# TensorE's program without its opening wait for the tokens' transfer, in an eight-core attention and expert kernel

### Which function is being tuned?

```python
# x: 16 x 128 x 128 float32, ctx_1024: 16 x 77 x 128 float32
x = x + _L0_xattn_ref(_layernorm(x), ctx_1024, mask, W, b)          # one head
x = x + _L0_ffn_ref(_layernorm(x), ...)                              # 8 experts of 128, top 1
x = x + _L1_xattn_ref(_layernorm(x), ctx_1024, ctx_1024, ...)        # 16 heads of 64
x = x + _L1_ffn_ref(_layernorm(x), ...)                              # 8 experts of 512, top 2
x = x + _L2_xattn_ref(_layernorm(x), ctx_1024, ctx_1024, ...)        # one head
x = x + _L2_ffn_ref(_layernorm(x), ...)                              # low rank
x = x + _L3_xattn_ref(ctx_1024, _layernorm(x), mask, ...)            # 8 heads of 64
x = x + _L3_ffn_ref(_layernorm(x), ...)                              # self-attention, 8 experts of 512, top 1
```

```python
q = jnp.einsum('bqi,oi->bqo', query, W) + b
logits = jnp.einsum('bqd,bmd->bqm', q, memories) + (1.0 - mask) * NEG
out = jnp.einsum('bqm,bmd->bqd', softmax(logits), memories)
```

### What was edited?

TensorE's program no longer begins with a wait for the tokens' transfer. Its first wait is now the one of `KeysL0` for the constants. Each product that reads the tokens or the identity still waits for VectorE's `xn_ready`, which follows `in_x`.

```diff
@@ -1757,8 +1757,6 @@
 
         @block.tensor
         def _(pe):
-            pe.wait_ge(in_x, 16)
-
             def all_pe(name):
                 for stage in streams[name]:
                     yield from stage.pe(pe)
```

### What does the profiler show before the change?

The page is one execution under the profiler, slowest core; times in us unless marked ns, Lnnn a source line. Parts: engine busy times, 40 slices in busy tenths (PEclk is TensorE's granted clock), DMA queues, the critical chain, the costliest instruction groups (busy, mean ns, idle before and its releaser), DMA issues.

```text
span 183.2 us, 3785 instructions; the slowest of 8 cores (180.3 to 183.2 us)
## 1 busy us (share of the span) xinstructions
PE 162.0 (88%) x1380; PEld 143.4 (78%) x1380; DVE 105.5 (58%) x345; ACT 107.4 (59%) x333; POOL 29.2 (16%) x72
## 2 busy tenths in 40 slices
PE   0998897899889999999788799999779699999994
PEld 0977775678669999999675689788464579999994
DVE  0557498598798456122778745566798864221222
ACT  3065336686698636757645537683286956767570
POOL 1601003012335031000223110013211122000000
PEclk9999999999999999999999999999975999999999
DMA  5999999979920000000000000000000000000000
GB/s 144 256 235 253 285 342 345 353 268 330 390 100 4 0 2 4 0 0 4 0 0 5 0 0 0 5 0 2 4 0 0 0 4 0 4 2 0 0 4 29
DMA packets 2754, 15.44 MB, mean 84 GB/s; under 512 B 432, under 2 KB 1200, under 8 KB 1840
## 3 DMA queue, kind: packets, MB, share of 16 engines
q1 hardware_dynamic: 2592, 15.01, 25.6%
q10 hardware_dynamic: 144, 0.20, 0.3%
HBM read 15.07 MB, written 0.13 MB: 83 GB/s over the span
## 4 chain that ended last, share of the span: by engine, by line
PE 72%; DVE 10%; DMA 8%; ACT 4%; issue 2%; SPq 1%; POOL 1%; DVEq 0%
PE psum L496 17%; PE psum L482 16%; DMA l_w<-in_l 8%; PE psum L901 3%; PE psum L1188 3%; PE psum L1394 2%; PE psum L1210 2%; PE psum L1237 2%; PE psum L733 2%; PE psum L889 2%; PE psum L723 2%; PE psum L1403 1%; PE psum L895 1%; DVE small L568 1%; PE psum L266 1%
## 5 line engine op out<-in xcount | busy, mean ns | idle before, releaser
L555 ACT ACTIVATE ebuf<-psum,small 128x128 f32<-128x128 f32 x144 | 40.4, 380 | 15.8 <-PE psum L482 15.8
L496 PE MATMUL psum<-f_w,ebuf 128*128 128x128 f32 x288 | 37.9, 276 | 0.9 <-ACT cwT L541 0.9
L482 PE MATMUL psum<-xnT,f_w 128*128 128x128 f32 x288 | 37.4, 277 | 0.0
L496 PEld LDWEIGHTS psum<-f_w,ebuf 128*128 128x128 f32 x288 | 34.8, 192 | 1.5 <-issue 1.5
L482 PEld LDWEIGHTS psum<-xnT,f_w 128*128 128x128 f32 x288 | 34.6, 192 | 0.3 <-issue 0.2
L568 DVE SCALAR_TENSOR_TENSOR small<-psum,cw,small 128x128 f32<-128x128 f32 x32 | 11.0, 350 | 14.7 <-PE psum L496 14.0
L252 POOL TENSOR_TENSOR rstd<-ve,mhalf 128x1 f32<-128x1 f32 x18 | 9.9, 549 | 59.8 <-DVE ve L238 48.5
L568 DVE SCALAR_TENSOR_TENSOR moe<-psum,cw,moe 128x128 f32<-128x128 f32 x16 | 5.4, 350 | 9.7 <-PE psum L496 9.5
L396 PE MATMUL psum<-once 128*128 128x128 f32 x34 | 6.3, 341 | 4.7 <-DMA small<-in_small 4.7
L396 PEld LDWEIGHTS psum<-once 128*128 128x128 f32 x34 | 5.6, 249 | 4.7 <-DMA small<-in_small 4.7
L266 PE MATMUL psum<-small,xn 128*128 128x128 f32 x14 | 4.0, 295 | 5.6 <-DVE xn L247 5.6
(11 more groups left out here) (232 smaller groups left out, 325.3 us busy)
## 6 DMA issues: line engine op xcount, KB each, us to landing
f_w<-in_f SPq DMA_DIRECT2D x4, 2048.0 KB, 35.4
l_w<-in_l SPq DMA_DIRECT2D x4, 512.0 KB, 13.9
small<-in_small SPq DMA_DIRECT2D x1, 1458.5 KB, 19.9
f_w<-in_f SPq DMA_DIRECT2D x1, 1024.0 KB, 10.1
l_w<-in_l SPq DMA_DIRECT2D x1, 1024.0 KB, 22.7
rows<-in_rows SPq DMA_DIRECT2D x1, 320.0 KB, 15.6
small<-in_small SPq DMA_DIRECT2D x1, 216.0 KB, 4.7
small<-in_small ACTq DMA_DIRECT2D x1, 192.0 KB, 3.9
```

Of the source, the lines that this page charges most:

```text
L482: ins = pe.matmul(s.hidden(k), s.w1(k // M.fc, k % M.fc), tok(xnT, s.t), start=True, stop=True)
L496: ins = pe.matmul(s.y_at(e), s.h_at(e, c), s.w2(e, c), start=(c == 0), stop=(c == M.fc - 1))
L555: act.activation(s.h_at(k // M.fc, k % M.fc), s.hidden(k), M.func, bias=W(M.b1)[:, k:k + 1]).then_inc(hT_ready[t], 1)
```

### What were the times without the change?

| | before |
|---|---|
| time, median of 3 runs | 185.01 us (184.77 to 185.41) |
| time of the profiled execution | 185.11 us |
| its span, slowest core (cores: 180.3 to 183.2) | 183.2 us |
| PE busy, share of the span | 162.0 us, 88% |
| ScalarE, VectorE busy | 107.4 us (59%), 105.5 us (58%) |
| tokens and identity, 192 KB, issue to landing | 3.9 us |
| context and first weights, 149.5 KB, issue to landing | 3.7 us |
| `l1` transfers of 512 KB (4), median, issue to landing | 13.9 us |
| share of PE in the chain that ended last | 72% |

### Did it help?

The edit cost 0.72% of the run time.

The changed kernel takes 186.5 us (median of 11 runs, 184.72 to 187.87) against 185.06 us (11 runs, 183.78 to 185.82) of the kernel before: ratio 1.0072, 95% interval 1.0045 to 1.0099. It is slower by about 1.3 us. The ratio leaves out one run of the changed kernel, of 187.87 us, because it is over 1.5% above the fastest. The profiled execution took 186.5 us; its slowest core, core 4, has a span of 184.6 us (before: 183.2 us on core 3). PE's busy time rose from 162.0 to 163.8 us, although the work is the same.

A forecast was written before the change was run, and what follows sets the result against it. The slowest core was taken as held by PE's order, then by the value weights' transfer; the roughly 2.1 us lead becomes idle time there, sum 0, with 0.2 us allowed: 184.8 us, between 183.4 and 186.7 us.

The forecast's parts named there:

- The early start: At PE's start: constant products move to about 1.1 to 4.5 us, first attention and expert products come about 2.1 us earlier.
- The limit that it named, VectorE's norms: At the bias after the context's products: only 2.1 us earlier, about 7.0 us, as VectorE is in norms until 7.01 us.
- The transfer swallows the gain: At core 3's wait for the value weights: landing stays at 18.64 us, idle time grows from 0.98 to about 3.1 us.
- the 0.2 us allowed for another core being the last: Over the whole kernel: 0.2 us allowed because the core held last may differ between executions.
- The sum of 0 on this core: On core 3, at the value weights' wait: the earlier start becomes idle time, so the net gain is 0.
- The likeliest case: Whole kernel: 184.8 us, the lead lost at the value weights' wait; within 0.3% given 0.42.
- the rival: At the value weights' wait: longer pause lowers TensorE's clock to 1.2 GHz, about 1.7 us later, 186.7 us; slower given 0.26.

### Why was the prediction wrong?

The prediction was no change: 184.8 us as the likeliest, 0.42 for within 0.3% and 0.26 for slower. Measured was 186.5 us against 185.06, a ratio of 1.0072. The measured time lies inside the stated range of 183.4 to 186.7 us, but the main forecast had the wrong outcome.

**Main cause.** TensorE reaches the wait for the value weights about 2 us earlier, the last of them land when they did (18.66 us against 18.64), and in the pause so made, or shortly behind it, the granted TensorE clock falls from 1.00 (2.4 GHz) to 0.50 (1.2 GHz). On the slowest core the pause grew to 3.62 us, and the fixed piece of work behind it, from the first value product to the first folding product, took 6.47 us instead of 4.20 us. What moves the end of that piece moves the end of the kernel: with the wait for the value weights left out in both kernels, dropping the opening wait brought it 2.05 us earlier in the mean of the cores and the time came out 2.5 us shorter. With nine constant products put into the pause of the changed kernel the clock stayed at 1.00 on all cores, that piece took 4.1 to 4.2 us everywhere, and the time was that of the kernel before in eight runs (ratio 0.9995, interval 0.9959 to 1.0032); two further runs took 186.83 and 186.94 us, so it is not shown that all of the loss came back.

**The early start: right.** The prediction put the constant products at 1.1 to 4.5 us and the first expert products 2.1 us earlier. They ran from 1.08 to 4.44 us, and on the core that became the slowest the expert products came 2.1 us earlier (15.15 to 13.01 us). The limit that it named, VectorE's norms, held as well: on that core they ended at 6.72 us, and the product that reads the second sequence's tokens began at 6.78 us. The context's products came at 4.18 to 4.34 us, not at 4.7. On two cores the key weights then held TensorE, for 1.25 and 1.53 us, which the prediction did not have; on the second of these the clock fell there, and its expert products came 1.3 us later than before (16.09 against 14.83 us).

**The transfer swallows the gain: right.** The slowest core was predicted to wait about 3.1 us, until 18.64 us. The slowest core of the changed kernel waited 3.62 us, until 18.66 us. The core that had begun the same products at 16.88 us without a wait did not win up to 2.1 us either: its value weights landed just before 16.65 us, and then its clock fell. So nothing came of the 0.2 us allowed for another core being the last. With the value projection made to read weights that were already there, dropping the opening wait gave 182.1 us against 184.61 us: the 2 us exist and are lost at this one wait.

**The sum of 0 on this core: the step that failed.** The likeliest case took the longer pause as free: what is idle longer is waited for anyway. It had the price of the pause in hand, the first products' 240 ns a record against 127 ns later, and kept it as the rival, with 0.26 for a slower kernel. In the profiled execution the clock fell at this wait on five of eight cores, and on a sixth at an earlier one; on the slowest core the longer pause cost 2.27 us where the sum had 0. The time is that of the slowest core, so it is enough that one core with a late transfer falls; the chance should have been taken over eight cores, not over one. The earliest sign was in the trace of before: three cores already waited about 1 us there, and 2 us more was about to come on top.

**The size in the rival: somewhat low.** It gave 1.7 us for the fall. The slowest core lost 2.27 us in the piece right behind the wait, the four others 1.4 to 1.7 us (5.58 to 5.82 us against 4.10 to 4.20). The median still rose by only 1.4 us, and in the profiled executions the slowest cores compared differ by 0.9 us the other way in the rest of the span. So that the rival's 186.7 us lies so near the measured 186.5 us is partly luck. Both profiled executions show a second fall, between 132 and 142 us, on five cores before and six after, at moments and of lengths that differ from core to core. It lasted about 6.8 us on the slowest core before and about 3.4 us on the slowest core after (worked out from stretches of 2 us), which goes the way of the 0.9 us; that it makes them up is not shown.

**Is the thin early start to blame?** It is not needed. The changed kernel's TensorE starts at 1.1 us and has gaps of up to 0.7 us before the first attention, which could itself bring the clock down. With the opening wait kept and only the value weights' transfer issued later, TensorE paused for 5.92 to 10.27 us after as dense a start as before, and the clock fell to 0.50 on all eight cores, with the piece behind at 6.0 to 6.9 us. On three of the cores it fell 2.1 to 2.3 us after TensorE had stopped, so a pause of 3.62 us would have been enough there. Whether the early start makes a fall likelier is open. The Trainium skill, page "TensorE: Matmul & The Clock Gate", section "HAM oscillation — how this bites in real kernels", describes the same mechanism for products that wait for a transfer of the next tile: the wait lets the clock gate close, and the next tile begins at half rate. This case's traces agree, with 0.50 granted behind the pause and 1.91 us where 1.05 us was taken at full clock; on two of the five cores the clock fell only 1.2 and 1.4 us after the products behind the pause had begun.

### What carries over to other kernels?

Starting TensorE earlier is worth only what the next transfer it waits for allows, and where the work ahead of that transfer ends earlier the pause grows and is not free: here 2 us of lead turned into 2.27 us of loss on the slowest core. Before taking away an early wait, find the next wait on a transfer in the engine's order, add the lead to its idle time on every core, and price a fall of the clock there; the cores with the latest transfers set the time. A wait at the very start may look like pure waste and still be what keeps a later pause short, as here: at most 1.01 us with it, up to 3.62 us without. Constant products put into that pause kept the clock at 1.00 here.

### What did the runs show of the hardware?

- The granted clock fell here with pauses of little more than 2 us, and not by their length alone. At the value weights' wait of the changed kernel, cores that paused 2.17, 2.41, 2.68, 3.07 and 3.62 us fell, those with 1.27 and 1.94 us did not; but one core fell after a pause of only 1.53 us at the key weights. There, in the next two lines (timeline, then the stretch from 12 to 15 us, of core 2 of the changed kernel), the twelve key records take 3.37 us where 1.74 us was taken at full clock:

```profile
11.91 3.37 PE L714 MATMUL psum<-small,l_w 128*128 128x154 f32 x12 [1.53 <-DMA l_w<-in_l]
```

```profile
12.00:15.00 3.00, 3.00 (x12) 3.00 (x13) 0.64 (x1) 0.00 (x0) 0.00 (x0) 0.50 0.99 290
```

- The granted clock column reads 1.00 in the first microseconds, although the first 14 records take 240 ns each (3.36 us) and the same shape takes 121 ns later (2.17 us for 18 in the pause that was filled with constant products). At the very start the pace has to be read from the durations, not from that column. On core 4 of the changed kernel:

```profile
0.00:3.00 3.00, 1.92 (x9) 1.92 (x10) 0.00 (x0) 1.58 (x3) 0.53 (x9) 1.00 0.31 66
```

- Exchanging two transfers of 512 KB on one queue did not lengthen TensorE's longest wait for the one now issued second: 1.06 us, where 1.01 us was seen before, in one profiled execution each. Issued behind 2.3 MB it was waited for until 23.55 to 27.21 us, against 18.64 us at most before. So one place in the order did not set its landing here, and several did.
